# First cross attention: the pair of weights behind the transposed context, the natural context in two transfers

## The edit

The transfer of `pair` is issued behind the two of `ctxT`. The products that use it (`mkq`, and the one for `kqT`) stand behind the first scores in TensorE's program. One product with `blank` ahead of the scores is gone, and four stand between the scores of batches 1 and 2, in bank 6. `ctxN` arrives in two transfers by key tiles (first tiles 0 and 1 of all batches, then 2 and 3), with a layout that puts the tile first, and TensorE waits for each half ahead of the products that read it. The programs of VectorE, ScalarE and GpSimd stay as they were.

```diff
-FILL = dict(start=6, s0=1, x=4, y5=1, v3=1, s3=3, o3=2)
+FILL = dict(start=6, s0=4, x=4, y5=1, v3=1, s3=3, o3=2)
...
             sp.dma_start(head[:], A["early"][:, A_HEAD:A_HEAD + N_HEAD]).then_inc(s["head_in"], 16)
-            sp.dma_start(pair[:], A["early"][:, A_PAIR:A_PAIR + 2 * P + 1]).then_inc(s["pair_in"], 16)
             for h in range(2):
                 half_ctx = slice(h * 2 * NCTX, (h + 1) * 2 * NCTX)
                 sp.dma_start(ctxT[:, half_ctx], A["early"][:, A_CTX + half_ctx.start:A_CTX + half_ctx.stop]).then_inc(s[f"ctxT{h}_in"], 16)
+            sp.dma_start(pair[:], A["early"][:, A_PAIR:A_PAIR + 2 * P + 1]).then_inc(s["pair_in"], 16)
             sp.dma_start(w0[:, W_VS:W_H], A["w0"]).then_inc(s["w0_in"], 16)
-            sp.dma_start(ctxN[:], A["ctxN"]).then_inc(s["ctxN_in"], 16)
+            for h in range(2):
+                tiles = slice(h * B * KC // 2, (h + 1) * B * KC // 2)
+                sp.dma_start(ctxN[:, tiles], A["ctxN"][:, tiles]).then_inc(s[f"ctxN{h}_in"], 16)
...
-            t.wait_ge(s["pair_in"], 16)
-            mm(PS[:, 6, 0:P + 1], pair[:, 0:P], pair[:, P:2 * P + 1]).then_inc(s["mkq_mm"], 1)
-            mm(PS[:, 3, 0:P], pair[:, P:2 * P], for_all(cv(C_BKC)), stop=False)
             gate(for_all(cv(C_BG)), ident, start=True)
             t.wait_ge(s["bvd"], 2)
             mix(E_BANK, for_all(bvd[:, 1:2]), ident, start=True)
-            t.wait_ge(s["mkq"], 1)
-            mm(PS[:, 3, 0:P], mkq[:, 0:P], yT[:], start=False).then_inc(s["kq_mm"], 1)
             mix(B_BANK, for_all(bvd[:, 0:1]), ident, start=True)
...
             mix(B_BANK, ident, x0d[:])
-            fill(0, FILL["s0"])
             t.wait_ge(s["qpT"], 1)
             for b in range(B):
                 if b % 2 == 0:
                     t.wait_ge(s[f"ctxT{b // 2}_in"], 16)
                 last = mm(PS[b * L:(b + 1) * L, 0, :], qpT[:, b * L:(b + 1) * L], ctxT[:, b * NCTX:(b + 1) * NCTX])
+                if b == 1:
+                    fill(6, FILL["s0"])
             last.then_inc(s["s0_mm"], 1)
+            t.wait_ge(s["pair_in"], 16)
+            mm(PS[:, 6, 0:P + 1], pair[:, 0:P], pair[:, P:2 * P + 1]).then_inc(s["mkq_mm"], 1)
+            mm(PS[:, 3, 0:P], pair[:, P:2 * P], for_all(cv(C_BKC)), stop=False)
+            t.wait_ge(s["mkq"], 1)
+            mm(PS[:, 3, 0:P], mkq[:, 0:P], yT[:], start=False).then_inc(s["kq_mm"], 1)
...
-            t.wait_ge(s["ctxN_in"], 16)
             for c in range(KC):
                 if c == 0:
+                    t.wait_ge(s["ctxN0_in"], 16)
                     t.wait_ge(s["p0T"], 1)
                 if c == KC // 2:
+                    t.wait_ge(s["ctxN1_in"], 16)
                     t.wait_ge(s["p0T"], 2)
                 for b in range(B):
-                    last = mm(PS[b * L:(b + 1) * L, 0, 0:D], p0T[:, c, b * L:(b + 1) * L], ctxN[:, b * KC + c],
+                    last = mm(PS[b * L:(b + 1) * L, 0, 0:D], p0T[:, c, b * L:(b + 1) * L], ctxN[:, c * B + b],
                               start=(c == 0), stop=(c == KC - 1))
...
-        "ctxN": ctx.reshape(B * KC, P, D).transpose(1, 0, 2),
+        "ctxN": ctx.reshape(B, KC, P, D).transpose(2, 1, 0, 3).reshape(P, KC * B, D),
```

## The computation

```python
def _L0_xattn_ref(char_emb, subword_emb, ...):       # layernorm(x), ctx
    Q_char = char_emb @ Wq_c.T + bq_c
    K_sub, V_sub = subword_emb @ Wk_s.T + bk_s, subword_emb @ Wv_s.T + bv_s
    char2sub = softmax(Q_char @ K_sub.T * scale) @ V_sub
    Q_sub = subword_emb @ Wq_s.T + bq_s
    K_char, V_char = char_emb @ Wk_c.T + bk_c, char_emb @ Wv_c.T + bv_c
    sub2char = softmax(Q_sub @ K_char.T * scale) @ V_char
    sub2char = _interp_linear(sub2char, L_char)      # 512 -> 32 positions
    gate = sigmoid(concat(char2sub, sub2char) @ Wg.T + bg)
    return gate * char2sub + (1 - gate) * sub2char
```

## Baseline

| what | before |
|---|---|
| median of 3 runs | 110.91 us (110.22 to 110.92) |
| the profiled execution's own time | 111.15 us |
| its span in the profile | 109.4 us |
| granted TensorE clock | 1.0 |
| PE busy | 99.8 us (91%) |
| DVE busy | 68.2 us (62%) |
| ACT busy | 50.0 us (46%) |
| POOL busy | 13.8 us (13%) |
| DMA | 14.22 MB, mean 130 GB/s, nearly all in the first 38 us |
| transfer of `ctxT`, 2 x 512 KB | 4.4 and 6.9 us from issue to landing |
| transfer of `ctxN`, 1024 KB | 9.4 us |
| transfer of `pair`, 128.5 KB | 2.8 us |

### Profiler output for the unedited kernel

One profiled execution on the slowest core, in us unless ns is written; L12 is line 12 of the kernel. 1 busy time (PEld: TensorE's weight loads), 2 busy tenths in 40 slices (PEclk: granted clock), 3 DMA queues, 4 the chain that ended last, 5 costly groups with the idle time before them and its releaser, 6 DMA issues.

```text
span 109.4 us, 2602 instructions
## 1 busy us (share of the span) xinstructions
PE 99.8 (91%) x977; PEld 83.2 (76%) x977; DVE 68.2 (62%) x217; ACT 50.0 (46%) x134; POOL 13.8 (13%) x42
## 2 busy tenths in 40 slices
PE   6898899999889999999999896989898979999991
PEld 6692779687579999999997554555676858999990
DVE  0311646685764866657775779798976495576462
ACT  5120622658553643244673579595900450652220
POOL 2601003401050100002211210101003000200000
PEclk9999999999999999999999999999999999999999
DMA  2999999999999810000000000000000000000000
GB/s 42 287 369 400 363 340 418 417 426 417 445 439 397 337 43 0 3 0 6 0 0 3 0 0 0 6 0 0 0 6 0 0 0 6 0 0 0 0 6 24
DMA packets 3339, 14.22 MB, mean 130 GB/s; under 512 B 504, under 2 KB 1152, under 8 KB 2432
## 3 DMA queue, kind: packets, MB, share of 16 engines
q1 hardware_dynamic: 3328, 14.06, 33.1%
HBM read 13.99 MB, written 0.07 MB: 129 GB/s over the span
## 4 chain that ended last, share of the span: by engine, by line
PE 67%; DVE 16%; DMA 6%; issue 3%; ACT 2%; SPq 2%; POOL 1%; DVEq 0%; POOLq 0%
PE PS L996 62%; DVE nmx L685 7%; DMA ctxT<-in_early 6%; PE PS L1312 3%; DVE ctxN L695 1%; PE PS L1180 1%; DVE ex L513 1%; DVE um L532 1%; ACT xe L941 1%; DVE mx L511 1%; DVE m L448 1%; POOL rs L345 1%; DVE ctxT L695 1%; ACT vb L858 1%; ACT e L876 1%
## 5 line engine op out<-in xcount | busy, mean ns | idle before, releaser
L996 PE MATMUL PS<-yT,wab 128*128 128x128 f32 x120 | 14.8, 276 | 0.0
L934 ACT ACTIVATE sa<-PS,head 128x128 f32<-128x128 f32 x32 | 9.3, 367 | 11.0 <-PE PS L996 11.0
L996 PEld LDWEIGHTS PS<-yT,wab 128*128 128x128 f32 x120 | 14.0, 192 | 0.1
L941 ACT ACTIVATE xe<-PS,nmx 128x512 f32<-128x512 f32 x16 | 10.8, 686 | 4.2 <-DVE nmx L685 4.2
L1312 PEld LDWEIGHTS PS<-head,xe 128*128 128x128 f32 x64 | 6.7, 140 | 6.9 <-ACT xe L941 5.4
L1312 PE MATMUL PS<-head,xe 128*128 128x128 f32 x64 | 10.0, 283 | 2.1 <-ACT xe L941 1.0
L685 DVE TENSOR_REDUCE nmx<-PS 128x1 f32<-128x512 f32 x16 | 9.9, 683 | 2.0 <-PE PS L996 2.0
L617 DVE SCALAR_TENSOR_TENSOR hT<-PS,head,sa 128x128 f32<-128x128 f32 x28 | 8.0, 343 | 3.5 <-ACT sa L934 1.8
L996 PE MATMUL PS<-blank 128*128 128x128 f32 (+1 forms) x41 | 8.2, 339 | 1.0 <-POOL blank L332 1.0
L996 PE MATMUL PS<-wdn,hT 128*128 128x128 f32 x64 | 8.4, 277 | 0.0
L345 POOL TENSOR_TENSOR rs<-mv,half 128x1 f32<-128x1 f32 x7 | 4.0, 570 | 32.3 <-DVE mv L407 30.0
(11 more groups left out here) (248 smaller groups left out, 190.8 us busy)
## 6 DMA issues: line engine op xcount, KB each, us to landing
wab<-in_wab SPq DMA_DIRECT2D x4, 1024.0 KB, 15.7
wgu<-in_wgu SPq DMA_DIRECT2D x1, 2304.0 KB, 24.6
wdn<-in_wdn SPq DMA_DIRECT2D x4, 512.0 KB, 17.2
wdo<-in_wdo SPq DMA_DIRECT2D x1, 1152.0 KB, 27.4
ctxT<-in_early SPq DMA_DIRECT2D x2, 512.0 KB, 5.6
ctxN<-in_ctxN SPq DMA_DIRECT2D x1, 1024.0 KB, 9.4
w<-in_w SPq DMA_DIRECT2D x1, 512.0 KB, 10.0
w<-in_w SPq DMA_DIRECT2D x1, 384.0 KB, 7.3
```

Of the source, the lines that this page charges most:

```text
L934: a.activation(sa[:, n % 4], PS[:, ab_banks(e, f)[0], f * P:(f + 1) * P], ACT.Silu, bias=cv(C_B1A + n)).then_inc(s["sa"], 1)
L941: a.activation(xe[:, n % 3], PS[:, s_bank(n), :], ACT.Exp, bias=nmx[:, n:n + 1], accum_out=smx[:, n:n + 1]).then_inc(s["xe"], 1)
L996: return t.matmul(o, lhsT, rhs, start=start, stop=stop, skip_group_check=True)
```

## Measured

Run time went up by 1.6%.

The changed kernel took 112.44 us (median of 4, 111.83 to 112.55) against 110.64 us before (median of 4): a ratio of 1.0164, with a 95% interval of 1.0114 to 1.0214. It is slower by over 1%, by 1.8 us.

A forecast was written before the change was run, and what follows sets the result against it. It took the first cross attention as a chain through scores, softmax and the natural-context product, TensorE waiting only briefly. Sum: -0.45 + 0.5 + 0.2 - 0.15 = +0.1 us on 110.91, so 111.0 us, between 110.4 and 111.6.

The forecast's parts named there:

- the blanks fill a wait: First cross attention: TensorE busy until about 8.9 us; second half of transposed context lands near 9.0 us, 0.45 us sooner.
- The bound on the gain: First cross attention: even a far earlier landing of the transposed context can't give more than 0.6 us.
- The chain behind the scores: Two products and two copies with the pair: exponential 0.5 us later relative to the scores' end, transposes 0.2 more.
- The natural context in halves: Products with the natural context: two transfers save at most the 0.16 us idle at 13.22 us, summed as -0.15.
- The strongest way to a slower kernel: Transposed context no sooner, pair late, whole added chain shows: about 112.1 us; slower by over 1% given 0.08.
- The start: Three products and one blank leave TensorE's queue ahead of the first scores, which start near 7.04 instead of 7.93 us.

## Review

### Why the prediction was wrong

**The main cause.** The change put four products with zeros (blanks) between the scores of batches 1 and 2, and these cost about 2.0 us: with them the kernel stood at 1.0164 of before, without them at 0.9979 (0.9951 to 1.0008). Part of it is their own time, the rest is that they break up a group. The scores of the four batches go to 32 output partitions each and run side by side: unbroken, their eight passes took 1.10 us; broken, each group of four took 1.05 us. From the first start to the last end the scores took 3.12 us in the changed kernel, 2.02 more than unbroken: 1.09 us are the blanks, 0.93 us the lost overlap. One blank in that place brought the kernel to 1.0086 (1.0041 to 1.0131), 1.2 us over none. The same four blanks ahead of all scores brought it to 1.0047 (1.0013 to 1.0081), 1.3 us less than between them.

**The step that failed: the blanks fill a wait.** The prediction let TensorE be busy with the blanks until 8.9 us and put the landing of the second half of the transposed context at 9.0 us, 0.45 us sooner than before, so that the blanks would cost nothing. Both moments were wrong. The blanks lasted until 9.80 us: the scores started 0.69 us later than forecast (7.73 against 7.04), and four blanks took 1.09 us, not the 0.9 that this leaves for them. The data landed at 7.3 us. TensorE never waited for them, and the scores ended 0.33 us later than before (10.85 against 10.52), where 0.45 us sooner was forecast: 0.78 us of the miss. The early landing is not what made these 0.78 us, since a landing at 9.0 us would also have come ahead of the end of the blanks. It is what made the blanks needless, so that taking them out gave 2.0 us.

**The bound on the gain was wrong too.** The prediction said that even a far earlier landing can't give more than 0.6 us. That is what its blanks until 8.9 us and another 1.05 us for the second group leave of 10.52 us. It took the two groups of scores one after the other, as they stand in the kernel before; but there a wait for data of 0.49 us stood between them. Without blanks the scores ended at 8.47 us, 2.05 us before those of the kernel before.

**The chain behind the scores: right in kind, too small.** The prediction had the two products and two copies with the pair delay the exponential by 0.5 us against the end of the scores, and the transposes by 0.2 us more. The exponential came 1.49 us after the scores instead of 1.03, 0.46 us later; that term held. The transposes came 2.58 us after the scores instead of 1.65, 0.93 us later, not 0.7: the small scores of the second direction that read the second copy (sixteen passes) and the two weight products, in TensorE's order between that copy and the transposes, put in 0.47 us. With this chain alone, on the old transfers and without new blanks, the kernel took 1.0091 times the time of before (1.0053 to 1.0129), 1.0 us.

**The natural context in halves: off the path.** Forecast was a gain of 0.15 us. In the traces the stretch from the transposes to the products with it shrank by 0.06 us (0.99 against 1.05), and alone it made no difference that shows (1.0024, 0.9987 to 1.0061). In the kernel before, the transfer had landed at 12.9 us and the first copy of the probabilities ended at 13.07, so the products with it waited for the copy last, and a sooner landing could give nothing.

**The sum.** In the profiled executions: +0.33 (end of the scores) + 0.93 (chain) - 0.06 (natural context) = +1.20 us, the difference of the spans. Forecast was -0.45 + 0.7 - 0.15 = +0.1. Of the other 0.6 us between the medians, 0.5 is that the profiled execution of the kernel before was slower than its median by that much; where it lost them stays open. The strongest way to a slower kernel that the prediction named, a context that lands no sooner and a late pair, did not happen: the context landed 2.1 us sooner and met a queue already full.

**The start.** Three products and one blank had left the queue ahead of the scores, and they were to start 0.89 us sooner. They started 0.20 us sooner (7.73 against 7.93). The difference is in the pace of TensorE's first products. The same product of the query, in the trace of before and in that of the changed kernel:

```profile
5.28 0.49 PE L996 MATMUL PS<-yT,mqk 128*128 128x128 f32 x2 [0.16 <-DVE yT L441]
```

```profile
5.22 0.80 PE L998 MATMUL PS<-yT,mqk 128*128 128x128 f32 x2
```

Back to back, passes over 128 columns started 0.213 us apart up to 6.8 us in the changed kernel, and 0.111 us apart from there on; in the kernel before the pace changed at about 4.4 us. The clock records of the two traces begin at just these moments, at 6.82 and at 4.44 us, with full speed (1.00, 2.4 GHz). Ahead of them the traces hold no record, and the views print 1.00 there too; the pace is that of 1.2 GHz. In both, TensorE had done the same twelve passes with zeros from 0.98 us on. The change of pace came at 4.1 to 7.2 us over all eight traces, though up to 4.4 us TensorE's program is the same in all, so the moved products can't be the reason. The transfers aren't either: with the transfers of before and only the products moved it came at 7.2 us.

What it does to the scores can be read off the five kernels that have the changed order of products. The sooner the pace changed (4.9, 5.5, 6.0, 6.8 and 7.2 us), the sooner TensorE was through with all ahead of the scores and their blanks (7.03, 7.08, 7.37, 7.73 and 7.99 us). The forecast of 7.04 us fits the executions with an early change, as that of the kernel before was. The Trainium skill, on the page TensorE: Matmul & The Clock Gate, section Part 1: The HAM clock gate, says that the number of slow matmuls at the start differs from run to run of one kernel. The traces here, one run of each kernel, agree with that as far as they go. In the kernel before, the wait of 0.49 us for the context can take up a part of a late start; the changed kernel has no wait there, so all of it is on the path. So 0.69 us of the 1.20 us between the two spans may come from this. Its share in the 1.8 us between the medians stays open.

**What stays open.** The landing moved by 1.1 to 2.1 us when a transfer of 128.5 KB went from ahead to behind. One issue (0.47 us) and its bytes (0.35 us at the 369 GB/s of that stretch) make an estimate of 0.8 us for it. The traces show where most of the rest is. A transfer lands in 16 parts. In the kernel before, 15 parts of the second half had landed at 7.95 us and the last one at 9.43; with only the natural context in halves it was 8.24 and 9.29. With only the products moved the parts ended together (8.68 and 8.85 us), and with the pair behind the last part was at 7.3 to 7.8 us. So the wait of 0.49 us in the kernel before, from which the prediction reckoned, was for one late part of sixteen; why that part is late isn't shown. A blank that writes only 32 partitions wasn't tried: that it is the full width of a blank that breaks up the group is not shown.

### What to carry to other kernels

Before you put filler, or any other product, into a loop of matmuls that write different 32-partition strips, look whether the strips run side by side: compare the time of the whole group with that of one half. A filler that was sized against a wait must be sized again when the same change moves the transfer that ended the wait; look for an idle time with that releaser in the new trace, and if it is gone, the filler is on the path. A start that was read from one trace holds only for an execution whose clock rises as early; where a wait behind it has gone, nothing takes up the difference. When work moves behind a critical product, add not only its own chain but all that stands in program order behind its last link and ahead of the next critical instruction.

### What the runs showed of the hardware

- Four batches of scores (128 x 32 weights, 512 columns, float32, two passes each) with output partitions of their own took 1.10 us together; two of them took 1.05 us. One 128 x 128 product with zeros between the second and the third made it two groups, 2.45 us in all.
- The second half of the transposed context landed at 7.3 to 7.8 us in five traces with a 128.5 KB transfer behind it, and at 8.9 to 9.4 us in three traces with that transfer ahead. In two of these three, 15 of its 16 parts had landed 1.5 and 1.1 us ahead of the last one.
- TensorE's first passes over 128 columns started 0.213 us apart, and 0.111 us apart from a moment on that lay anywhere from 4.1 to 7.2 us over eight traces. In the six traces that hold clock records, the first record, at full speed, begins at that moment.
